# Thirty row gathers on eight slots instead of six chains, folded in two rounds, with the index list loaded first

## The chip, the cores and the metric

The kernel runs on the 8 cores of one Trainium2 chip, each core on its own eighth of the batch, with no exchange between them. The metric is the device time of the slowest core in microseconds. Before the change the median of three runs is 119.82 us (119.41 to 119.85).

## The reference

A small network reads two lists of 30 feature numbers for each of 2048 positions. With `ft_w` of 512 x 4476:

```python
feats = zeros((2048, 4476)).at[batch, indices].set(1.0)   # a number listed twice counts once
w, b = clip(feats_white @ ft_w.T, -1, 1), clip(feats_black @ ft_w.T, -1, 1)
h = relu(concatenate([w, b], axis=1) @ w1.T + b1)          # 1024 -> 512
h = relu(h @ w2.T + b2)                                    # 512 -> 256
h = relu(h @ w3.T + b3)                                    # 256 -> 128
out = h @ wo.T + bo                                        # 128 -> 1
```

## The kernel before

A core has 256 positions and two sides, so four blocks of 128 positions by 512 hidden units. Three of them are made by TensorE: VectorE and TensorE build a multi-hot matrix from the indices, and TensorE multiplies it with the 35 weight tiles of 128 features (as a high and a low part in float32r). The fourth block is made by the DMA queues: for each of the 30 places of the list, GpSimd issues one indirect DMA (L317) that fetches 128 rows of 512 float32, one row for each position, 256 KB in all, from the table `feature_rows`.

These 30 gathers run in `CHAINS = 6` chains of `STEPS = 5`. Chain c has its own tile `sums[c]`: its first gather writes it (plain), the four others add to it in the DMA (accumulating), and each waits until the one before it in its chain has landed (`gathered[c]`). GpSimd issues them step by step, six chains in turn. At the end VectorE adds the six tiles with five additions (L387), and clips the sum (L400). TensorE then transposes the block (L563, its fourth transpose, `turn(3)`) and goes on with the second layer (L587).

Before the gathers GpSimd has a chain of small instructions (L273 to L304) that compares the 30 numbers of a position with each other and sends the repeated ones to a row of zeros: it reads `listed`, loaded third on SyncE's queue, and leaves `rows_wanted`. Behind it GpSimd makes the high part of one pair of weight tiles (L309, `POOL_PAIR`).

Weight tiles come in 12 chunks on SyncE's queue into a ring of 16 tiles (`STAGE_RING`), 4 tiles or 1 MB in most chunks; chunks 2 and 3 come a second time on GpSimd's queue with a cast. Chunk 10 holds tiles 36 to 39, chunk 11 tiles 40 to 42. SyncE issues a chunk only when the low parts of the tiles whose places it takes have been made (`wait_low`). For each pair of tiles ScalarE makes the high part (L438), which from tile 12 on waits for TensorE to be done with the tile 12 before it, and VectorE subtracts it to get the low part (L228, `make_low`), in the order of the pairs. TensorE takes both parts of tiles 12 to 29 in order. So the work around the change is ordered by the order of instructions on each engine, and by these semaphores:

```python
for j in range(STEPS):
    for c in range(CHAINS):
        if j:
            pool.wait_ge(gathered[c], 16 * j)
```

Of the kernel before, what the change touches and what calls it, by code (L numbers as in the profile page):

```python
# [6 lines left out]
ACTIVE = 30  # L7
FEATURES = 4476
HIDDEN = 512
BATCH = 2048  # L10
TILE = 128
# [14 lines left out]
CHAINS = 6  # L26
STEPS = ACTIVE // CHAINS


# [34 lines left out]
HIGH_BEFORE = {16: 0}  # L64

POOL_PAIR = 1
# [15 lines left out]
def nnue_kernel(nc, indices, code_table, gather_indices, unit_matrix, weight_tiles, feature_rows, w2, w3,  # L82
# [4 lines left out]
    with ExitStack() as ctx:  # L87
# [31 lines left out]
        sums = [sb(f"sums{c}", [TILE, HIDDEN], F32) for c in range(CHAINS)]  # L119
# [58 lines left out]
        high_made_pool = sem("high_made_pool")  # L178
# [3 lines left out]
        gathered = [sem(f"gathered{c}") for c in range(CHAINS)]  # L182
        sum_steps = sem("sum_steps")
# [25 lines left out]
        def wait_low(engine, tile):  # L209
# [3 lines left out]
        rounded_pairs = [pair for pair in range(PAIRS)  # L213
                         if chunk_of[pair * PAIR] not in CAST_CHUNKS and pair != POOL_PAIR]

        def wait_high(engine, tile):
            if chunk_of[tile] in CAST_CHUNKS:
                engine.wait_ge(high_loaded[chunk_of[tile]], 16)
            elif tile // PAIR == POOL_PAIR:
                engine.wait_ge(high_made_pool, 1)  # L220
            else:
                engine.wait_ge(high_made, rounded_pairs.index(tile // PAIR) + 1)
# [11 lines left out]
        def _(sp):  # L234
            sp.dma_start(index[:, :], indices).then_inc(index_loaded, 16)
            sp.dma_start(low_codes, code_table[:, COUNTS:COUNTS + TILE, :]).then_inc(low_codes_loaded, 16)
            sp.dma_start(listed[:, :], gather_indices).then_inc(listed_loaded, 16)
# [18 lines left out]
            sp.wait_ge(gathered[CHAINS - 1], 16 * STEPS)  # L256
# [7 lines left out]
        def _(pool):  # L264
            nc.gpsimd.memset(zeros[:, :], 0.0).then_inc(warm_cleared, 1)  # L265
# [6 lines left out]
            pool.wait_ge(listed_loaded, 16)  # L272
            nc.gpsimd.tensor_copy(listed_float[:, :], listed[:, :]).then_inc(row_steps, 1)  # L273
# [8 lines left out]
            while left > 1:  # L282
# [6 lines left out]
                if left == CLIPPED_AT:  # L289
# [22 lines left out]
            for j in range(STEPS):  # L312
                for c in range(CHAINS):
                    if j:
                        pool.wait_ge(gathered[c], 16 * j)
                    pool.nop(nofuse=True)
                    nc.gpsimd.indirect_dma_start(  # L317
                        out=sums[c][:, :], out_offset=None, in_=feature_rows,
                        in_offset=bass.IndirectOffsetOnAxis(ap=rows_wanted[:, c * STEPS + j:c * STEPS + j + 1], axis=0),
                        compute_op=ALU.add if j else ALU.bypass).then_inc(gathered[c], 16)  # L320

        @block.vector
        def _(dve):
# [33 lines left out]

            for pair in range(EARLY_PAIRS):
                make_low(pair)
# [15 lines left out]
            def add_chains():  # L375
                added_at, distance = [0] * CHAINS, 1
                adds = []
                while distance < CHAINS:
                    adds += [(c, c + distance, distance) for c in range(0, CHAINS - distance, 2 * distance)]
                    distance *= 2  # L380
                for number, (to, source, distance) in enumerate(adds):
                    for c in (to, source):
                        if added_at[c]:
                            dve.wait_ge(sum_steps, added_at[c])
                        else:
                            dve.wait_ge(gathered[c], 16 * STEPS)
                    nc.vector.tensor_tensor(sums[to][:, :], sums[to][:, :], sums[source][:, :], ALU.add)\  # L387
                        .then_inc(sum_steps, 1)
# [308 lines left out]
```

## Time and profile before

| | us |
|---|---|
| median of three runs | 119.82 |
| span of the profiled execution, slowest core (6) | 118.0 |
| spans of the other cores | 115.5 to 117.9 |
| TensorE busy | 88.0 |
| GpSimd busy | 64.8 |
| VectorE busy | 59.6 |
| ScalarE busy | 39.9 |
| time in the kernel's queue of gathers, as a share of 16 DMA engines' span | 45.9% |

The span runs from the first to the last instruction of a core; what lies around it, 1.8 us up to the median, is in the time of a run but not in the trace. Times in rows are us from the span's start. A DMA has two times: that of its issue on the engine, and that of its landing, when its semaphore is complete.

### The profile page before, as it was taken

What the parts mean: (1) busy time and instruction counts of PE and PEld (TensorE: products, weight loads), DVE (VectorE), ACT (ScalarE), POOL (GpSimd) and SP (SyncE); (2) the same over time, 40 slices, a digit from 0 to 9 for tenths busy, and PEclk for the clock granted to TensorE, in tenths of its full rate; (3) what the DMA queues carried; (4) which work ended last, traced back from release to release, by engine and by line L of the source; (5) the groups of instructions that cost most, each with busy time, mean ns of one, the idle gap of its engine ahead of it and who ended that gap; (6) DMA issues with size and microseconds to landing.
All of it is one profiled execution on the core that took longest, in us unless ns stands there. A gap on an engine that the chain in (4) does not pass through costs nothing.

```text
span 118.0 us, 1282 instructions; the slowest of 8 cores (115.5 to 118.0 us)
## 1 busy us (share of the span) xinstructions
PE 88.0 (75%) x470; PEld 70.6 (60%) x470; DVE 59.6 (50%) x76; ACT 39.9 (34%) x57; POOL 64.8 (55%) x51
## 2 busy tenths in 40 slices
PE   5899995999999999999999999900000000699992
PEld 1367673677888888888888879900000000699990
DVE  0799999958959334528546646000000225570830
ACT  5078787472077060624653241200000000200624
POOL 6002999888877357558507878788787800000000
PEclk9999999599999999999999999998555555559999
DMA  3699798994999999999999998999999991500000
GB/s 90 109 278 303 182 293 246 286 364 147 311 199 243 283 301 326 340 317 322 301 269 210 179 153 139 156 122 164 126 149 135 138 156 37 206 0 0 0 0 6
DMA packets 7088, 22.37 MB, mean 190 GB/s; under 512 B 1208, under 2 KB 1705, under 8 KB 5673
## 3 DMA queue, kind: packets, MB, share of 16 engines
q0 software_dynamic: 4224, 9.96, 45.9%
q1 hardware_dynamic: 2722, 12.18, 33.2%
q10 hardware_dynamic: 135, 0.13, 0.4%
q8 instruction: 4, 0.07, 0.3%
q14 instruction: 3, 0.02, 0.1%
HBM read 22.28 MB, written 0.00 MB: 189 GB/s over the span
## 4 chain that ended last, share of the span: by engine, by line
DMA 46%; POOL 24%; PE 12%; issue 11%; POOLq 2%; DVE 2%; SPq 1%; ACT 1%; ACTq 0%; DVEq 0%
DMA sums<-feature_rows_dram,rows_wanted 38%; POOL sums L317 12%; DMA listed<-gather_indices_dram 8%; PE banks L587 7%; POOL marks L286 4%; POOLq L87 2%; POOL listed_float L273 2%; POOL marks L275 2%; PE banks L626 2%; DVE sums L387 1%; POOL marks L279 1%; PE banks L563 1%; POOL high_part L309 1%; POOL listed_float L301 1%; PE banks L617 1%
## 5 line engine op out<-in xcount | busy, mean ns | idle before, releaser
L317 POOL DMA_INDIRECT sums<-feature_rows_dram,rows_wanted x30 | 48.2, 1607 | 19.1 <-DMA sums<-feature_rows_dram,rows_wanted 12.5
L486 PE MATMUL banks<-high_part,multihot 128*128 128x512 f32 x105 | 34.7, 418 | 0.0
L228 DVE TENSOR_TENSOR low_part<-stage,high_part 128x1024 fp32r<-128x1024 f32 (+1 forms) x22 | 25.7, 1200 | 17.8 <-ACT high_part L438 15.7
L486 PE MATMUL banks<-low_part,multihot 128*128 128x512 f32 x105 | 29.4, 390 | 0.0
L438 ACT ACTIVATE high_part<-stage 128x1024 fp32r<-128x1024 f32 (+1 forms) x17 | 17.1, 1031 | 22.6 <-DMA stage<-weight_tiles_dram 14.2
L486 PEld LDWEIGHTS banks<-high_part,multihot 128*128 128x128 f32 x105 | 20.2, 195 | 4.0 <-ACT multihot L428 0.5
L486 PEld LDWEIGHTS banks<-low_part,multihot 128*128 128x128 f32 x105 | 19.7, 188 | 4.0
L563 PE MATMUL banks<-identity,sums 128*128 128x128 f32 x4 | 1.1, 435 | 24.6 <-DVE sums L400 24.6
L428 ACT ACTIVATE multihot<-banks 128x560 fp32r<-128x560 f32 x24 | 15.3, 638 | 8.3 <-PE banks L481 6.6
L481 PE MATMUL banks<-high_hot,low_hot 120*128 120x140 f16 x96 | 16.4, 306 | 1.8 <-DVE low_hot L345 1.7
L387 DVE TENSOR_TENSOR sums<-sums 128x512 f32<-128x512 f32 x5 | 3.4, 691 | 24.7 <-DMA sums<-feature_rows_dram,rows_wanted 24.7
L563 PEld LDWEIGHTS banks<-identity,sums 128*128 128x128 f32 x4 | 0.7, 216 | 24.8 <-DVE sums L400 24.8
L481 PEld LDWEIGHTS banks<-high_hot,low_hot 120*128 120x128 f16 x96 | 9.5, 121 | 7.9 <-DVE low_hot L345 4.9
L456 ACT ACTIVATE hidden_high<-banks 128x512 fp32r<-128x512 f32 x4 | 2.4, 598 | 34.5 <-PE banks L563 34.5
L345 DVE TENSOR_TENSOR low_hot<-codes,low 120x1024 f16<-120x1024 f16 (+1 forms) x13 | 11.2, 864 | 0.1
L345 DVE TENSOR_TENSOR high_hot<-codes,high 120x1120 f16<-120x1120 f16 (+1 forms) x13 | 10.5, 811 | 0.0
L587 PE MATMUL banks<-hidden_high,high_part 128*128 128x256 f32 x32 | 9.8, 319 | 0.0
L587 PE MATMUL banks<-hidden_high,low_part 128*128 128x256 f32 x32 | 9.4, 309 | 0.0
L504 PE MATMUL banks<-zeros 128*128 128x512 f16 x16 | 7.0, 530 | 1.3 <-POOL zeros L265 1.3
L587 PE MATMUL banks<-hidden_low,high_part 128*128 128x256 f32 x32 | 7.7, 302 | 0.0
L587 PEld LDWEIGHTS banks<-hidden_high,high_part 128*128 128x128 f32 x32 | 7.1, 222 | 0.0
L587 PEld LDWEIGHTS banks<-hidden_high,low_part 128*128 128x128 f32 x32 | 7.0, 219 | 0.0
(43 smaller groups left out, 56.1 us busy)
## 6 DMA issues: line engine op xcount, KB each, us to landing
stage<-weight_tiles_dram SPq DMA_DIRECT2D x9, 1024.0 KB, 13.9
high_part<-weight_tiles_dram POOLq DMA_DIRECT2D x2, 1024.0 KB, 10.8
stage<-weight_tiles_dram SPq DMA_DIRECT2D x2, 512.0 KB, 5.6
stage<-weight_tiles_dram SPq DMA_DIRECT2D x1, 768.0 KB, 13.1
w_sb<-w_dram SPq DMA_DIRECT2D x1, 512.0 KB, 3.6
sums<-feature_rows_dram,rows_wanted POOLq DMA_INDIRECT x30, 7.1
codes<-codes_dram ACTq DMA_DIRECT2D x1, 131.2 KB, 2.9
w_sb<-w_dram SPq DMA_DIRECT2D x1, 128.0 KB, 4.0
```

The costliest lines, as they stand in the source:

```text
L228: return engine.tensor_tensor(low_part[:, in_ring(pair, RING), :], stage[:, in_ring(pair, STAGE_RING), :], high_part[:, in_ring(pair, RING ...
L286: nc.gpsimd.tensor_tensor(marks[:, :, 0:half], marks[:, :, 0:half], marks[:, :, left - half:left], ALU.mult).then_inc(row_steps, 1)
L317: nc.gpsimd.indirect_dma_start(out=sums[c][:, :], out_offset=None, in_=feature_rows, in_offset=bass.IndirectOffsetOnAxis(ap=rows_wanted[:, ...
L345: last = nc.vector.tensor_tensor(hot[:, slots, :, :], table.unsqueeze(1).to_broadcast(shape), wanted[:, quads].rearrange("p (g q) -> p g q ...
L387: nc.vector.tensor_tensor(sums[to][:, :], sums[to][:, :], sums[source][:, :], ALU.add)\
L428: nc.scalar.activation(multihot[:, :, g * GROUP_COLUMNS:(g + 1) * GROUP_COLUMNS].rearrange("p h (q b) -> p h q b", b=QUAD), count_ring[:, ...
L438: nc.scalar.activation(high_part[:, in_ring(pair, RING), :], stage[:, in_ring(pair, STAGE_RING), :], ACT.Copy).then_inc(high_made, 1)
L481: last = nc.tensor.matmul(count_ring[:, g % COUNT_RING, q, 0:COUNTS], low_hot[:, g % HOT_RING, :, q], high_hot[:, g % HOT_RING, :, q], sta ...
L486: return nc.tensor.matmul(transform[:, b, :], multihot[:, tile, b * TILE:(b + 1) * TILE], part[:, tile % RING, :], start=tile == FIRST_ORD ...
L504: nc.tensor.matmul(transform[:, 0, :], zeros[:, 0:TILE], zeros[:, :], start=True, stop=True)
L563: last = nc.tensor.transpose(turned[i % 2][:, m * TILE:(m + 1) * TILE], source[:, m * TILE:(m + 1) * TILE], identity[:, :])
L587: last = nc.tensor.matmul(layer1[:, t, 0:ROWS], part[:, tile % RING, t * TILE:(t + 1) * TILE], hidden[:, side, m, :], stop=final, start=si ...
```

## The change

The 30 gathers go to 8 slots of one tile `sums` (128 x 8 x 512) in two rounds. Round one: 8 plain gathers, then 8 accumulating ones, one to each slot. VectorE then folds the eight slots to two (2048 columns, then 1024 columns), ahead of the low part of pair 13, and GpSimd waits for both folds before gather 16. Round two: 6 plain gathers to slots 2 to 7, then 8 accumulating ones to slots 0 to 7. At the end VectorE folds 8 slots to 1 in three additions (2048, 1024 and 512 columns) and clips. Plain gathers are 14 instead of 6, accumulating ones 16 instead of 24.

The index list moves from third on SyncE's queue to first on ScalarE's. Gather 0 is issued as soon as the list has landed, with the numbers as they are (the first of a list can't repeat an earlier one). The high part of pair 1 moves from GpSimd to ScalarE, ahead of its 21st `multihot` instruction.

```diff
-CHAINS = 6
-STEPS = ACTIVE // CHAINS
+SLOTS = 8
+FIRST_ROUND = 2 * SLOTS
+KEPT = 2
+GATHER_PLAN = [(slot, again) for again in (False, True) for slot in range(SLOTS)]
+GATHER_PLAN += [(slot, False) for slot in range(KEPT, SLOTS)] + [(slot, True) for slot in range(SLOTS)]
+FOLDS = 2
+LAST_FOLDS = 3
...
-HIGH_BEFORE = {16: 0}
-POOL_PAIR = 1
+HIGH_BEFORE = {16: 0, 20: 1}
+FIRST_FOLD_BEFORE = 13
...
-            sp.dma_start(listed[:, :], gather_indices).then_inc(listed_loaded, 16)
...
-            sp.wait_ge(gathered[CHAINS - 1], 16 * STEPS)
+            sp.wait_ge(gathered[SLOTS - 1], 16 * 4)
...
             pool.wait_ge(listed_loaded, 16)
+            gather(0, listed)
...
-            wait_loaded(pool, POOL_PAIR)
-            nc.gpsimd.tensor_copy(high_part[:, in_ring(POOL_PAIR, RING), :],
-                                  stage[:, in_ring(POOL_PAIR, STAGE_RING), :]).then_inc(high_made_pool, 1)
...
+            for number in range(1, ACTIVE):
+                slot, again = GATHER_PLAN[number]
+                before = sum(slot == other for other, _ in GATHER_PLAN[:number])
+                if before and again:
+                    pool.wait_ge(gathered[slot], 16 * before)
+                if number == FIRST_ROUND:
+                    pool.wait_ge(slots_added, FOLDS)
+                gather(number, rows_wanted)
...
+            def fold(first_round, left, folds):
+                if left == SLOTS:
+                    for slot in range(SLOTS):
+                        turns = sum(slot == other for other, _ in GATHER_PLAN[:FIRST_ROUND if first_round else ACTIVE])
+                        dve.wait_ge(gathered[slot], 16 * turns)
+                if folds:
+                    dve.wait_ge(slots_added, folds)
+                nc.vector.tensor_tensor(sums[:, 0:left // 2, :], sums[:, 0:left // 2, :], sums[:, left // 2:left, :],
+                                        ALU.add).then_inc(slots_added, 1)
+
             for pair in range(EARLY_PAIRS):
+                if pair == FIRST_FOLD_BEFORE:
+                    fold(True, SLOTS, 0)
+                    fold(True, SLOTS // 2, 1)
                 make_low(pair)
...
             clip(2)
-            add_chains()
-            dve.wait_ge(sum_steps, CHAINS - 1)
+            fold(False, SLOTS, FOLDS)
+            fold(False, SLOTS // 2, FOLDS + 1)
+            fold(False, SLOTS // 4, FOLDS + 2)
+            dve.wait_ge(slots_added, FOLDS + LAST_FOLDS)
...
+            act.dma_start(listed[:, :], gather_indices).then_inc(listed_loaded, 16)
             act.dma_start(high_codes, code_table[:, 0:COUNTS, :]).then_inc(high_codes_loaded, 16)
```

On GpSimd's queue, where the list of 30 numbers is first used, there stood before:

```order
L265 MEMSET zeros 128x512
L268 DMA high_part<-weight_tiles_dram 128x2048 x2
L273 CAST listed_float<-listed 128x30 [waits listed_loaded]
L275 ISA
L275 TENSOR_TENSOR marks<-listed_float 128x900 [waits row_steps]
```

and there stands now:

```order
L276 MEMSET zeros 128x512
L279 DMA high_part<-weight_tiles_dram 128x2048 x2
L271 DMA sums<-feature_rows_dram,listed 128x512 [waits listed_loaded]
L285 CAST listed_float<-listed 128x30
L287 ISA
L287 TENSOR_TENSOR marks<-listed_float 128x900 [waits row_steps]
```

The gather out of `listed` stands ahead of the chain that makes `rows_wanted`. Behind that chain, where the gathers begin, GpSimd had before:

```order
L304 TENSOR_SCALAR rows_wanted<-listed_float 128x30 [waits row_steps]
L309 CAST high_part<-stage 128x1024 [waits chunk1_loaded,row_steps]
L317 DMA sums<-feature_rows_dram,rows_wanted 128x512 x6
L317 DMA sums<-feature_rows_dram,rows_wanted 128x512 [waits gathered0]
L317 DMA sums<-feature_rows_dram,rows_wanted 128x512 [waits gathered1]
L317 DMA sums<-feature_rows_dram,rows_wanted 128x512 [waits gathered2]
L317 DMA sums<-feature_rows_dram,rows_wanted 128x512 [waits gathered3]
```

and has now, from the last instruction of the chain to the start of the second round:

```order
L316 TENSOR_SCALAR rows_wanted<-listed_float 128x30 [waits row_steps]
L271 DMA sums<-feature_rows_dram,rows_wanted 128x512 [waits row_steps]
L271 DMA sums<-feature_rows_dram,rows_wanted 128x512 x6
L271 DMA sums<-feature_rows_dram,rows_wanted 128x512 [waits gathered0]
L271 DMA sums<-feature_rows_dram,rows_wanted 128x512 [waits gathered1]
...
L271 DMA sums<-feature_rows_dram,rows_wanted 128x512 [waits gathered6]
L271 DMA sums<-feature_rows_dram,rows_wanted 128x512 [waits gathered7]
L271 DMA sums<-feature_rows_dram,rows_wanted 128x512 [waits slots_added]
L271 DMA sums<-feature_rows_dram,rows_wanted 128x512 x5
L271 DMA sums<-feature_rows_dram,rows_wanted 128x512 [waits gathered0]
```

The cast is gone, and one gather waits for `slots_added`. On VectorE, in the run of subtractions that make the low parts, there stood before:

```order
L228 TENSOR_TENSOR low_part<-stage,high_part 128x1024 [waits chunk5_loaded,high_made] x2
L228 TENSOR_TENSOR low_part<-stage,high_part 128x1024 [waits chunk6_loaded,high_made] x2
L228 TENSOR_TENSOR low_part<-stage,high_part 128x1024 [waits chunk7_loaded,high_made] x2
L228 TENSOR_TENSOR low_part<-stage,high_part 128x1024 [waits chunk8_loaded,high_made] x2
L228 TENSOR_TENSOR low_part<-stage,high_part 128x1024 [waits chunk9_loaded,high_made] x2
```

and stands now:

```order
L232 TENSOR_TENSOR low_part<-stage,high_part 128x1024 [waits chunk6_loaded,high_made] x2
L232 TENSOR_TENSOR low_part<-stage,high_part 128x1024 [waits chunk7_loaded,high_made]
L373 TENSOR_TENSOR sums<-sums 128x2048 [waits gathered4,gathered5,gathered3,gathered6,gathered2,gathered7,gathered1,gathered0]
L373 TENSOR_TENSOR sums<-sums 128x1024 [waits slots_added]
L232 TENSOR_TENSOR low_part<-stage,high_part 128x1024 [waits chunk7_loaded,high_made]
L232 TENSOR_TENSOR low_part<-stage,high_part 128x1024 [waits chunk8_loaded,high_made] x2
```

The two folds stand between the low parts of pairs 12 and 13, both of chunk 7; the first of them waits for all eight slots.

## Rows read from the trace of the kernel before

**Rows 1.** The chain that ended last: start us, us, what; slowest core.

```profile
1.64 9.46 DMA listed<-gather_indices_dram
...
31.56 12.45 DMA sums<-feature_rows_dram,rows_wanted
...
44.05 0.70 issue
44.75 19.51 DMA sums<-feature_rows_dram,rows_wanted
...
65.01 6.89 DMA sums<-feature_rows_dram,rows_wanted
...
92.68 5.92 DMA sums<-feature_rows_dram,rows_wanted
...
99.30 0.70 DVE sums L387
...
100.74 0.44 DVE sums L400
```

**Rows 2.** TensorE in order of time, around tile 26 and after its last wait.

```profile
59.16 0.84 PE L486 MATMUL banks<-low_part,multihot 128*128 128x512 f32 x3
...
101.22 1.11 PE L563 MATMUL banks<-identity,sums 128*128 128x128 f32 x4 [24.55 <-DVE sums L400]
```

**Rows 3.** Engines' busy time in two stretches: PE, PEld, DVE, ACT, POOL; clock, DMA share, GB/s.

```profile
20.30:30.00 9.70, 9.65 (x50) 6.97 (x49) 8.07 (x10) 4.91 (x8) 8.57 (x11) 0.82 0.80 265
...
52.75:64.30 11.55, 11.55 (x53) 9.56 (x52) 7.16 (x6) 5.72 (x6) 6.26 (x4) 1.00 1.07 282
```

**Rows 4.** GpSimd in order of time: start us, us, line, operation, idle before.

```profile
11.15 2.33 POOL L273 CAST listed_float<-listed 128x30 f32<-128x30 int32 x1 [8.53 <-DMA listed<-gather_indices_dram]
...
25.47 0.29 POOL L304 TENSOR_SCALAR rows_wanted<-listed_float 128x30 int32<-128x30 f32 x1
...
27.04 2.04 POOL L317 DMA_INDIRECT sums<-feature_rows_dram,rows_wanted  x1 [0.17 <-issue]
...
33.79 0.94 POOL L317 DMA_INDIRECT sums<-feature_rows_dram,rows_wanted  x1 [0.30 <-issue]
35.04 1.01 POOL L317 DMA_INDIRECT sums<-feature_rows_dram,rows_wanted  x1 [0.31 <-issue]
...
53.52 2.53 POOL L317 DMA_INDIRECT sums<-feature_rows_dram,rows_wanted  x1 [0.69 <-issue]
...
90.83 1.54 POOL L317 DMA_INDIRECT sums<-feature_rows_dram,rows_wanted  x1 [0.30 <-issue]
92.68 1.54 POOL L317 DMA_INDIRECT sums<-feature_rows_dram,rows_wanted  x1 [0.30 <-issue]
```

**Rows 5.** VectorE in order of time, runs of one instruction merged.

```profile
26.90 5.77 DVE L228 TENSOR_TENSOR low_part<-stage,high_part 128x1024 fp32r<-128x1024 f32 x5 [1.63 <-POOL high_part L309]
34.00 5.30 DVE L228 TENSOR_TENSOR low_part<-stage,high_part 128x1024 fp32r<-128x1024 f32 x4 [1.33 <-ACT high_part L438]
...
48.53 2.36 DVE L228 TENSOR_TENSOR low_part<-stage,high_part 128x1024 fp32r<-128x1024 f32 x2 [2.96 <-ACT high_part L438]
53.41 2.36 DVE L228 TENSOR_TENSOR low_part<-stage,high_part 128x1024 fp32r<-128x1024 f32 x2 [2.52 <-ACT high_part L438]
```

**Rows 6.** DMA issues by line: KB each, median us to landing.

```profile
index<-indices_dram SPq DMA_DIRECT2D x1, 45.0 KB, 2.7
```

**Rows 7.** Landing of the first gather, issued at 27.04.

```profile
DMA to landing us min/median/max: 9.7/9.7/9.7
```

**Rows 8.** Landing of the sixth gather, issued at 36.35.

```profile
DMA to landing us min/median/max: 16.4/16.4/16.4
```

**Rows 9.** SyncE's issue of weight chunk 10, in order of time.

```profile
45.65 0.33 SPq L248 DMA_DIRECT2D stage<-weight_tiles_dram  x1
```

**Rows 10.** Landing of that chunk.

```profile
DMA to landing us min/median/max: 14.6/14.6/14.6
```

More of the change, by code:

```diff
@@ L25 @@
 COLUMNS = len(BLOCKS) * TILE
-CHAINS = 6
-STEPS = ACTIVE // CHAINS
+SLOTS = 8
[3 more added lines that the diff above has]
+GATHER_PLAN += [(slot, False) for slot in range(KEPT, SLOTS)] + [(slot, True) for slot in range(SLOTS)]
+assert len(GATHER_PLAN) == ACTIVE
+FOLDS = 2
+LAST_FOLDS = 3
 QUAD = 4
@@ L118, in nnue_kernel @@
         rows_wanted = sb("rows_wanted", [TILE, ACTIVE], I32)
-        sums = [sb(f"sums{c}", [TILE, HIDDEN], F32) for c in range(CHAINS)]
+        sums = sb("sums", [TILE, SLOTS, HIDDEN], F32)
         identity = sb("identity", [TILE, TILE], F32)
@@ L177, in nnue_kernel @@
         high_made = sem("high_made")
-        high_made_pool = sem("high_made_pool")
         low_made = sem("low_made")
@@ L181, in nnue_kernel @@
         row_steps = sem("row_steps")
-        gathered = [sem(f"gathered{c}") for c in range(CHAINS)]
-        sum_steps = sem("sum_steps")
+        gathered = [sem(f"gathered{c}") for c in range(SLOTS)]
+        slots_added = sem("slots_added")
         sums_clipped = sem("sums_clipped")
@@ L210, in wait_low @@
             engine.wait_ge(low_made, tile // PAIR + 1)
-        rounded_pairs = [pair for pair in range(PAIRS)
-                         if chunk_of[pair * PAIR] not in CAST_CHUNKS and pair != POOL_PAIR]
+        rounded_pairs = [pair for pair in range(PAIRS) if chunk_of[pair * PAIR] not in CAST_CHUNKS]
         def wait_high(engine, tile):
@@ L218, in wait_high @@
                 engine.wait_ge(high_loaded[chunk_of[tile]], 16)
-            elif tile // PAIR == POOL_PAIR:
-                engine.wait_ge(high_made_pool, 1)
             else:
@@ L264, in _, with gather @@
         def _(pool):
+            def gather(number, rows):
+                slot, again = GATHER_PLAN[number]
+                pool.nop(nofuse=True)
+                nc.gpsimd.indirect_dma_start(
+                    out=sums[:, slot, :], out_offset=None, in_=feature_rows,
+                    in_offset=bass.IndirectOffsetOnAxis(ap=rows[:, number:number + 1], axis=0),
+                    compute_op=ALU.add if again else ALU.bypass).then_inc(gathered[slot], 16)
             nc.gpsimd.memset(zeros[:, :], 0.0).then_inc(warm_cleared, 1)
@@ L306, in _ @@
             pool.wait_ge(row_steps, steps + 4)
-            wait_loaded(pool, POOL_PAIR)
-            nc.gpsimd.tensor_copy(high_part[:, in_ring(POOL_PAIR, RING), :],
-                                  stage[:, in_ring(POOL_PAIR, STAGE_RING), :]).then_inc(high_made_pool, 1)
[L312 to L320, printed above, removed]
+            for number in range(1, ACTIVE):
+                slot, again = GATHER_PLAN[number]
+                before = sum(slot == other for other, _ in GATHER_PLAN[:number])
[4 more added lines that the diff above has]
+                gather(number, rows_wanted)
         @block.vector
@@ L372, in clip @@
                                         ALU.min, ALU.max).then_inc(transform_clipped, 1)
[L375 to L388, printed above, removed]
-                    added_at[to] = number + 1
             clip(0)
@@ L397, in _ @@
             clip(2)
-            add_chains()
-            dve.wait_ge(sum_steps, CHAINS - 1)
-            nc.vector.tensor_scalar(sums[0][:, :], sums[0][:, :], 1.0, -1.0, ALU.min, ALU.max).then_inc(sums_clipped, 1)
+            fold(False, SLOTS, FOLDS)
+            fold(False, SLOTS // 2, FOLDS + 1)
+            fold(False, SLOTS // 4, FOLDS + 2)
+            dve.wait_ge(slots_added, FOLDS + LAST_FOLDS)
+            nc.vector.tensor_scalar(sums[:, 0, :], sums[:, 0, :], 1.0, -1.0, ALU.min, ALU.max).then_inc(sums_clipped, 1)
             make_hidden0_low(2)
@@ L554, in turn @@
                     pe.wait_ge(sums_clipped, 1)
-                    source = sums[0]
+                    source = sums[:, 0, :]
                 else:
```

## The prediction

> **What bounds the kernel now.** I read the chain of waits first, from its end. TensorE's last 15 us begin at 101.22, when the transposes of the gathered block start; the row gives 24.55 us of idle time before them [rows 2]. So nothing that TensorE does between 30 and 76 sets the end. Ahead of it the chain is one long train of gathers: the index list lands at 1.64 + 9.46 = 11.1, GpSimd works out `rows_wanted` until 25.47 + 0.29 = 25.8, the first gather is issued at 27.04, the last at 92.68, and that one lands 5.92 later at 98.6; three additions and a clip follow [rows 1, 4].
>
> The train has three speeds. While weights stream beside it, it goes by landings. The first plain gather lands at 27.04 + 9.7 = 36.7, the third at 31.56 + 12.45 = 44.0, the sixth at 36.35 + 16.4 = 52.75 [rows 1, 7, 8]: (52.75 - 44.0) / 3 = 2.9 us per plain gather. The ninth lands at 44.75 + 19.51 = 64.26 [rows 1], so three accumulating ones took 11.5 us, 3.84 each; the DMA share in that stretch is 1.07 [rows 3], the engines are full. Then the weights are in, and the backlog drains: the fifteenth lands at 65.01 + 6.89 = 71.9 [rows 1], six in 7.64 us, 1.27 each. From there on it goes by GpSimd's issue, one accumulating gather per 92.68 - 90.83 = 1.85 us [rows 4].
>
> **The change, part by part.** *Earlier start.* The list is now the first load of ScalarE's queue. I take the time of the load that is first on SyncE's today, 2.7 us [rows 6]: it lands near 3.5 instead of 11.1. GpSimd then issues gather 0 out of the unfiltered column (0.94 to 2.04 us [rows 4], and 0.3 ahead of what follows), and runs the same chain from the cast of the list to `rows_wanted`, 25.8 - 11.15 = 14.6 us [rows 4]: 3.5 + 1.5 + 0.3 + 14.6 = 19.9. GpSimd's own cast of a weight pair goes to ScalarE, where it lies under TensorE's slack. Gather 1 is issued near 20.3, 6.7 us earlier than the first one now. Before it, gather 0 has the queue to itself behind the two casting loads.
>
> *When the first round lands (T).* VectorE's fold waits for sixteen gathers, eight plain and eight accumulating. With the speeds of today: gather 1 at 20.3 + 9.7 = 30.0; six plain ones at 2.9 bring 47.4; accumulating ones at 3.84 until the weights are in. Chunk 10 of the weights lands at 45.65 + 14.6 = 60.3 [rows 9, 10]; chunk 11 waits for the low part of pair 13, which now stands behind the fold, so it doesn't compete. (60.3 - 47.4) / 3.84 = 3.4 gathers; the other 4.6 at 1.27 take 5.9: T = 66.2, say 66. Lower bound: gather 1 lands after only 5.92, as the last one does, both rates under weights are a fifth better (2.3 and 3.1), as if the share of 0.80 between 20.3 and 30 [rows 3] were to be had, and the weights are in 2 us sooner: 26.2 + 13.8 = 40.0, then 5.9 gathers to 58.3 and 2.1 at 1.27, so 61. Upper bound: the spacing (44.0 - 36.7) / 2 = 3.6 for plain gathers: 51.6, then 2.3 at 3.84 and 5.7 at 1.27: 67.5, and 68.5 if draining costs 1.45.
>
> *The barrier.* This is the new wait, on two engines. VectorE reaches pair 13 after pair 12, at 48.53 + 1.18 = 49.7 [rows 5], and stands until T; behind it are eight subtractions. TensorE wants the low part of tile 26 at 59.16 [rows 2] and stops about 11.7 us; its 17.5 us of work from there to 76.7 then end near 70.9 + 17.5 = 88, near 91 with a clock that has fallen, still ahead of the sums. I cost that at nothing. GpSimd has issued gather 15 long before T and waits for both folds. A fold of 2048 columns: the 512 form takes 0.70 [rows 1], the 1024 form 1.15 to 1.18 (5.77/5, 2.36/2) [rows 5], so 0.5 more per 512: 2.2 to 2.3; the fold of 1024 is 1.2. With 0.1 for each start that is 3.7, and GpSimd needs 0.70 after a wait before a gather starts [rows 1]: gather 16 starts at T + 4.4.
>
> *Second round.* Fourteen gathers from there, six plain and eight accumulating. Here the rows show something that the averages hide. A plain gather takes 0.94 at 33.79, and 1.01 at 35.04, but 2.04 at 27.04, and the first three are 33.79 - 27.04 = 6.75 apart over three, 2.25 each [rows 4]. VectorE ran five subtractions without a gap from 26.90 to 32.67, and began its next at 34.00, after the 0.94 gather had started [rows 5]. The accumulating gather at 53.52 takes 2.53 against 1.54, and VectorE's subtraction of 1.18 had begun at 53.41, 0.11 before it [rows 4, 5]: it looks as if a gather's issue waits for the subtraction that is running, 0.99 there. After the fold VectorE has just such a run: the high parts of pairs 13 to 18 were made while it stood, six subtractions of 1.17, from T + 3.7 to T + 10.7. So three plain gathers at 2.25, three at 1.27 (0.95 + 0.30 and a little), 10.6 together; then eight accumulating ones, the last of them 7 x 1.85 = 13.0 after the first. It starts at T + 4.4 + 10.6 + 13.0 = T + 28.0 and lands 5.9 later, at T + 33.9. Chunk 11 beside it is 768 KB; it goes under the issue's pace. The eight slots hide the landings: a slot comes round again after more than 7 us.
>
> The Trainium skill (SBUF — State Buffer, section "Who interferes with whom") says that the second of VectorE and GpSimd to start blocks for the whole instruction, but infers that a subtraction of two SBUF operands doesn't hold up a gather's descriptors. The row of 53.52 speaks for the first and against that inference. By the inference the sum would be 3 us shorter; that is the first rival below.
>
> *Tail.* Now the last landing at 98.6 is followed by TensorE at 101.22, 2.6 us. After it there come folds of 2.25, 1.2 and 0.7 and the clip of 0.44 [rows 1], with starts 4.8 us: 2.2 more.
>
> **Sum.** TensorE restarts at T + 33.9 + 4.8 = T + 38.7 = 104.7, where it was 101.22: +3.5 us. The rest, cold clock and all, is the same work after as long a pause. The span of 118.0 becomes 121.5; the runs of before have a median of 119.82, 1.8 above that span, so 123.3 us. Put the other way, the change breaks even at T = 62.5. It issues 8 gathers as plain ones (0.6 us saved on each of them) and starts 6.7 us earlier, but empties the pipe once in the middle, where the second round can't start until the first is wholly in.
>
> **The rivals.** (a) *No interference after the fold*: gathers 16 to 18 take 0.95, not 2.25 less 0.3. Then 3 x 0.98 = 2.9 us come off: T + 35.8 = 101.8, +0.6, 120.4 us. For it speaks 1.01 at 35.04 beside the subtractions of 34.00 [rows 4, 5], against it 53.52. Chance 0.15.
> (b) *The first round lands early, and the change is faster.* Today the DMA share is only 0.80 between 20.3 and 30 [rows 3], when hardly a gather is in flight, and nothing says that the 9.7 us of the first landing come back. If the early gathers fill that idle time, T goes toward the lower bound of 61: 61 + 38.7 = 99.7, -1.5, 118.3 us. It decides below T = 62.5. Against it: the share is 1.07 ahead of the point where the round must finish, and at 66 ten gathers are in today (64.26 + 1.27), where sixteen must be. Chance 0.17.
> (c) *The list doesn't come early.* It took 9.46 us for 15 KB while the two casting loads ran [rows 1]; if ScalarE's place in line doesn't mend that, gather 1 starts 0.6 us after today's 27.04 and T is about 69: 107.7, +6.5, 126.3 us. Against it: the first load of a queue lands in 2.7, before those loads have descriptors out. Chance 0.08. A milder form is that the codes, second on ScalarE's queue now, take the list's place as the late load; that costs TensorE up to 7 us of its slack and the end nothing.
> My forecast, T of 64 to 68 with the interference, has 0.57 (121.5 to 125.3 us); 0.03 are for things unseen.
>
> **Numbers.** Runs of this kernel differ by 0.4%, so 0.5% or 0.6 us is what can be told from no change. Faster: most of (b), and a little of (a), 0.17. Same: half of (a), the edge of (b) and of the forecast, 0.13. Slower: the rest, 0.70. The range leaves out the lower half of (b) and (c): 119.4 to 125.4.
>
> **What would show it.** In the profile after: the list's landing near 3.5 and gather 1 near 20; VectorE idle from about 50 until T, the first wide fold starting at T near 66 and lasting 2.25; TensorE idle at tile 26 for some 11 us; gathers 16 to 18 at about 2 us each, the next three near 1; eight accumulating ones 1.85 apart; TensorE's restart 4.8 after the last landing. T decides most, then the length of gathers 16 to 18. I am wrong if T is under 62.5, or if accumulating gathers go faster than 1.85 apart once they are issued into an emptier queue.

## The result and the profile after

The changed kernel takes 120.92 us (median of 4, 120.43 to 122.24) against 119.61 for the kernel before (median of 4); the ratio is 1.0114, with an interval of 1.0061 to 1.0168. It is slower, by 1.1%, where 123.3 us (2.9%) was forecast. The profiled execution has a span of 119.3 us on its slowest core, core 2, and took 121.1. The longest of the four counts as a slow run, and the ratio is of the other three.

The page of the changed kernel, GpSimd's busy tenths and the DMA engines' in 40 slices of 3 us:

```profile
POOL 6798868777888870000000588778778100000000
...
DMA  4899999999999999999910197369899945000000
```

GpSimd is idle from the 16th slice to the 22nd, and the DMA engines have a hole from the 21st to the 23rd: the pipe has run empty. The chain that ended last, on core 2 as all rows of this section (start us, us, what):

```profile
0.73 2.10 DMA listed<-gather_indices_dram
...
16.39 9.39 DMA sums<-feature_rows_dram,rows_wanted
...
25.95 7.09 DMA sums<-feature_rows_dram,rows_wanted
...
42.87 19.28 DMA sums<-feature_rows_dram,rows_wanted
...
62.28 2.30 DVE sums L373
...
64.60 1.24 DVE sums L373
...
65.88 0.73 issue
...
91.31 5.71 DMA sums<-feature_rows_dram,rows_wanted
```

The list lands at 2.83 (before: 11.1 [rows 1]). Gather 1 lands at 16.39 + 9.39 = 25.78, gather 7, the last plain one of the round, at 25.95 + 7.09 = 33.04, and the last of the sixteen at 42.87 + 19.28 = 62.15: that is T, forecast at 66. The first folds of the other cores start between 60.4 and 63.8. GpSimd in order of time, the rows that answer to [rows 4]:

```profile
4.71 0.24 POOL L285 CAST listed_float<-listed 128x30 f32<-128x30 int32 x1
...
14.94 0.66 POOL L316 TENSOR_SCALAR rows_wanted<-listed_float 128x30 int32<-128x30 f32 x1
16.39 1.27 POOL L271 DMA_INDIRECT sums<-feature_rows_dram,rows_wanted  x1 [0.79 <-POOL rows_wanted L316]
17.97 1.45 POOL L271 DMA_INDIRECT sums<-feature_rows_dram,rows_wanted  x1 [0.30 <-issue]
...
42.87 1.54 POOL L271 DMA_INDIRECT sums<-feature_rows_dram,rows_wanted  x1 [0.30 <-issue]
66.62 1.22 POOL L271 DMA_INDIRECT sums<-feature_rows_dram,rows_wanted  x1 [22.20 <-DVE sums L373]
68.14 1.94 POOL L271 DMA_INDIRECT sums<-feature_rows_dram,rows_wanted  x1 [0.30 <-issue]
70.39 1.94 POOL L271 DMA_INDIRECT sums<-feature_rows_dram,rows_wanted  x1 [0.30 <-issue]
72.63 1.96 POOL L271 DMA_INDIRECT sums<-feature_rows_dram,rows_wanted  x1 [0.30 <-issue]
74.90 1.96 POOL L271 DMA_INDIRECT sums<-feature_rows_dram,rows_wanted  x1 [0.30 <-issue]
77.16 0.95 POOL L271 DMA_INDIRECT sums<-feature_rows_dram,rows_wanted  x1 [0.30 <-issue]
78.41 1.57 POOL L271 DMA_INDIRECT sums<-feature_rows_dram,rows_wanted  x1 [0.30 <-issue]
...
91.31 1.54 POOL L271 DMA_INDIRECT sums<-feature_rows_dram,rows_wanted  x1 [0.30 <-issue]
```

The chain from the cast to `rows_wanted` takes 4.71 to 15.60, 10.9 us, where it took 14.6. The last gather of the first round is issued at 42.87, and the next one at 66.62, with 22.20 us of idle time between. The six plain gathers of the second round fill 66.62 to 78.41: one of 1.22, four of 1.94 to 1.96, one of 0.95. VectorE, to be read beside [rows 5]:

```profile
48.93 1.23 DVE L232 TENSOR_TENSOR low_part<-stage,high_part 128x1024 fp32r<-128x1024 f32 x1 [2.06 <-ACT high_part L446]
62.28 3.55 DVE L373 TENSOR_TENSOR sums<-sums 128x2048 f32<-128x2048 f32 x2 [12.12 <-DMA sums<-feature_rows_dram,rows_wanted]
65.75 8.03 DVE L232 TENSOR_TENSOR low_part<-stage,high_part 128x1024 fp32r<-128x1024 f32 x7
...
97.23 4.28 DVE L373 TENSOR_TENSOR sums<-sums 128x2048 f32<-128x2048 f32 x3 [15.07 <-DMA sums<-feature_rows_dram,rows_wanted]
```

It reaches the fold at 48.93 + 1.23 = 50.16, waits 12.12 us, folds for 3.55, and has seven subtractions in a row from 65.75 to 73.78, which is where the long gathers lie. TensorE, as in [rows 2]:

```profile
67.02 1.65 PE L494 MATMUL banks<-low_part,multihot 128*128 128x512 f32 x3 [4.47 <-DVE low_part L232]
...
102.03 1.11 PE L571 MATMUL banks<-identity,sums 128*128 128x128 f32 x4 [15.82 <-DVE sums L407]
```

The stop at tile 26 ends at 67.02 and is 4.47 us long, where 11.7 was forecast. And three stretches of the changed kernel, then one of the kernel before (columns as in [rows 3]: us, busy times, clock, DMA share, GB/s):

```profile
20.00:30.00 10.00, 10.00 (x66) 7.33 (x64) 8.21 (x12) 9.07 (x15) 8.17 (x7) 1.00 0.98 314
102.00:107.00 5.00, 4.97 (x24) 4.97 (x25) 3.08 (x4) 0.60 (x1) 0.00 (x0) 0.50 0.00 0
107.00:119.00 12.00, 10.06 (x78) 9.23 (x77) 3.31 (x10) 3.76 (x10) 0.00 (x0) 0.96 0.01 1
```

```profile
106.00:118.00 12.00, 9.72 (x79) 8.89 (x77) 3.33 (x10) 3.76 (x10) 0.00 (x0) 1.00 0.00 1
```

TensorE restarts at 102.03, 0.8 us later than before. The other 0.5 us of the longer span lies behind it: 17.3 us to the end, where there were 16.8. TensorE had stood idle from 86.2, 15.8 us, and the granted clock is at half (1.2 GHz) through the whole of 102 to 107. It comes back to full within the stretch after (mean 0.96), while in the kernel before the last 12 us have it throughout (1.00): 0.04 of 12 us is 0.5 us, by which the tail is longer. It differs from core to core: the others of the changed kernel take 15.9 to 17.3 us from there to their end.

### The profile page after: what moved, and what is told of

Read it like the earlier page. It is cut to its first block, busy times and chain, and to the rows that moved or that the text cites. A ratio compares the mean times of both kernels' runs of the same rounds, so it can differ in the third digit from the quotient of the medians.

```text
span 119.3 us, 1279 instructions; the slowest of 8 cores (115.6 to 119.3 us)
## 1 busy us (share of the span) xinstructions
PE 90.5 (76%) x470; PEld 71.8 (60%) x470; DVE 63.5 (53%) x76; ACT 40.3 (34%) x58; POOL 58.9 (49%) x50
## 4 chain that ended last, share of the span: by engine, by line
DMA 42%; POOL 24%; PE 12%; issue 11%; DVE 7%; POOLq 2%; ACT 1%; ACTq 0%; DVEq 0%
DMA sums<-feature_rows_dram,rows_wanted 40%; POOL sums L271 15%; PE banks L595 8%; DVE sums L373 7%; POOL marks L298 3%; DMA listed<-gather_indices_dram 2%; POOLq L95 2%; PE banks L634 2%; POOL marks L287 1%; POOL marks L291 1%; PE banks L571 1%; PE banks L625 1%; PE banks L644 1%; POOL listed_float L310 1%; POOL rows_wanted L316 1%
## 5 line engine op out<-in xcount | busy, mean ns | idle before, releaser
L271 POOL DMA_INDIRECT sums<-feature_rows_dram,rows_wanted x29 | 46.0, 1588 | 31.2 <-DVE sums L373 22.2
L494 PE MATMUL banks<-low_part,multihot 128*128 128x512 f32 x105 | 30.4, 401 | 4.5 <-DVE low_part L232 4.5
L446 ACT ACTIVATE high_part<-stage 128x1024 fp32r<-128x1024 f32 (+1 forms) x18 | 18.4, 1033 | 28.4 <-PE banks L494 19.3
L494 PEld LDWEIGHTS banks<-low_part,multihot 128*128 128x128 f32 x105 | 20.4, 195 | 9.1 <-DVE low_part L232 4.9
L373 DVE TENSOR_TENSOR sums<-sums 128x2048 f32<-128x2048 f32 (+2 forms) x5 | 7.7, 1545 | 27.3 <-DMA sums<-feature_rows_dram,rows_wanted 27.2
L436 ACT ACTIVATE multihot<-banks 128x560 fp32r<-128x560 f32 x24 | 14.8, 640 | 10.8 <-PE banks L489 9.9
L353 DVE TENSOR_TENSOR high_hot<-codes,high 120x1120 f16<-120x1120 f16 (+1 forms) x13 | 11.5, 884 | 3.3 <-DMA codes<-codes_dram 2.0
L571 PE MATMUL banks<-identity,sums 128*128 128x128 f32 x4 | 1.1, 434 | 15.8 <-DVE sums L407 15.8
L353 DVE TENSOR_TENSOR low_hot<-codes,low 120x1024 f16<-120x1024 f16 (+1 forms) x13 | 9.9, 761 | 0.0
L512 PE MATMUL banks<-zeros 128*128 128x512 f16 x16 | 8.0, 590 | 1.3 <-POOL zeros L276 1.3
## 6 DMA issues: line engine op xcount, KB each, us to landing
stage<-weight_tiles_dram SPq DMA_DIRECT2D x9, 1024.0 KB, 12.9
```

The costliest lines, as they stand in the source:

```text
L271: nc.gpsimd.indirect_dma_start(out=sums[:, slot, :], out_offset=None, in_=feature_rows, in_offset=bass.IndirectOffsetOnAxis(ap=rows[:, num ...
L353: last = nc.vector.tensor_tensor(hot[:, slots, :, :], table.unsqueeze(1).to_broadcast(shape), wanted[:, quads].rearrange("p (g q) -> p g q ...
L373: nc.vector.tensor_tensor(sums[:, 0:left // 2, :], sums[:, 0:left // 2, :], sums[:, left // 2:left, :], ALU.add).then_inc(slots_added, 1)
L436: nc.scalar.activation(multihot[:, :, g * GROUP_COLUMNS:(g + 1) * GROUP_COLUMNS].rearrange("p h (q b) -> p h q b", b=QUAD), count_ring[:, ...
L446: nc.scalar.activation(high_part[:, in_ring(pair, RING), :], stage[:, in_ring(pair, STAGE_RING), :], ACT.Copy).then_inc(high_made, 1)
L494: return nc.tensor.matmul(transform[:, b, :], multihot[:, tile, b * TILE:(b + 1) * TILE], part[:, tile % RING, :], start=tile == FIRST_ORD ...
```

## The experiments

All are measured against the kernel before, on the same chip as they. Each edit is shown against the kernel it changes, which is named.

**The early start alone.** From the kernel before:

```diff
-            sp.dma_start(listed[:, :], gather_indices).then_inc(listed_loaded, 16)
...
+            act.dma_start(listed[:, :], gather_indices).then_inc(listed_loaded, 16)
             act.dma_start(high_codes, ...)
```

> The kernel before (six chains, no rounds, GpSimd's cast where it was) with one edit: the index list is the first load of ScalarE's queue. Theory A (the early start is worth much, and the changed kernel gives it back at its barrier): the first gather starts near 18 to 20 instead of 27, the plain ones land in the stretch where the DMA engines have room, so when the weights are in (near 62) more gathers have landed and GpSimd's last stretch at 1.85 us per gather is shorter: last landing 88 to 92 instead of 98.6, time 110 to 113 us. Rival B (the start is worth little, because weights hold the gathers back until 62 whatever the start): last landing 96 to 98, time 117 to 119.5 us.

113.54 us, ratio 0.9473 (0.9435 to 0.9511). GpSimd's first and last gather, on the slowest core:

```profile
18.35 1.38 POOL L316 DMA_INDIRECT sums<-feature_rows_dram,rows_wanted  x1 [0.17 <-issue]
...
88.58 1.54 POOL L316 DMA_INDIRECT sums<-feature_rows_dram,rows_wanted  x1 [0.30 <-issue]
```

The first one is 8.7 us earlier than at 27.04, the last one 4.1 us earlier on this core, the slowest of its execution by 1.2 us; the medians differ by 5.9 us (119.39 to 113.54). The last landing is at 94.6 on this core, where theory A gave 88 to 92, and the time is 0.5 us above its range of 110 to 113; rival B (117 to 119.5) is far off. So the list alone gains 5.9 us, and needs nothing of the rest.

**No second round.** From the changed kernel:

```diff
-GATHER_PLAN += [(slot, False) for slot in range(KEPT, SLOTS)] + [(slot, True) for slot in range(SLOTS)]
+GATHER_PLAN += [(slot % SLOTS, True) for slot in range(ACTIVE - FIRST_ROUND)]
...
-FOLDS = 2
+FOLDS = 0
...
-                if number == FIRST_ROUND:
-                    pool.wait_ge(slots_added, FOLDS)
...
-                if pair == FIRST_FOLD_BEFORE:
-                    fold(True, SLOTS, 0)
-                    fold(True, SLOTS // 2, 1)
```

> The changed kernel without its second round: 8 plain gathers and 22 accumulating ones on the eight slots, no fold in the middle and no wait of GpSimd for it; list first, gather 0 early and the three folds at the end stay. Theory A: near 64 sixteen gathers have landed and 24 are issued, so six remain to be issued at 1.85 us each, the last landing is near 82 to 86, the tail 4.9 us, time 105 to 109 us. Rival C (it is the number of accumulating gathers that costs: eight more of them at 0.6 to 0.9 us more each, with the barrier worth only the 4.4 us between T and the next gather): time 120 to 124 us.

107.6 us, ratio 0.9015 (0.8949 to 0.9082): theory A. GpSimd, gathers 16, 19 and 29:

```profile
44.30 1.54 POOL L271 DMA_INDIRECT sums<-feature_rows_dram,rows_wanted  x1 [0.27 <-issue]
...
51.52 1.54 POOL L271 DMA_INDIRECT sums<-feature_rows_dram,rows_wanted  x1 [1.61 <-DMA sums<-feature_rows_dram,rows_wanted]
...
78.37 1.54 POOL L271 DMA_INDIRECT sums<-feature_rows_dram,rows_wanted  x1 [0.27 <-issue]
```

Gather 16 is issued at 44.30, not 66.62, though it accumulates into a slot that must have landed first. While weights stream, gathers go out as landings allow, those from 19 to 23 waiting 1.6 to 2.6 us; the last starts at 78.37, 12.9 us earlier than in the changed kernel. TensorE follows:

```profile
89.13 1.12 PE L565 MATMUL banks<-identity,sums 128*128 128x128 f32 x4 [7.79 <-DVE sums L401]
```

**The wait alone, put back** into that kernel, with no fold and no second set of plain gathers:

```diff
+                if number == FIRST_ROUND:
+                    for other in range(SLOTS):
+                        pool.wait_ge(gathered[other], 16 * 2)
                 gather(number, rows_wanted)
```

> The kernel without the second round (8 plain and 22 accumulating gathers, folds only at the end) with one wait put back: GpSimd issues gather 16 only when all sixteen gathers before it have landed. No fold in the middle, nothing waits on VectorE. Theory A (the wait itself is the cost, since GpSimd needs 1.85 us per gather and loses the time in which it could have issued eight of them ahead): gather 16 starts near 65, the last of fourteen starts 13 x 1.85 = 24 us later, lands near 95 and the time is 117.5 to 119.5 us, 10 to 12 above the kernel without the wait. Rival D (the folds, VectorE's subtractions and the held weight chunk cost the rest, and the wait only a part): time 110 to 114 us.

120.28 us, ratio 1.0049 (1.0012 to 1.0086). The wait alone costs 12.7 us between the two medians, which are of two chips, and 12.4 by the two ratios; 10 to 12 was expected, and the time is 0.8 us above theory A's range of 117.5 to 119.5. Rival D (110 to 114) falls.

```profile
43.13 1.54 POOL L271 DMA_INDIRECT sums<-feature_rows_dram,rows_wanted  x1 [0.30 <-issue]
65.00 1.54 POOL L271 DMA_INDIRECT sums<-feature_rows_dram,rows_wanted  x1 [20.33 <-DMA sums<-feature_rows_dram,rows_wanted]
...
90.15 1.54 POOL L271 DMA_INDIRECT sums<-feature_rows_dram,rows_wanted  x1 [0.30 <-issue]
```

This also prices the rest of the second round. From its gather 16 to the last there are 90.15 - 65.00 = 25.15 us with fourteen accumulating gathers, and 91.31 - 66.62 = 24.69 in the changed kernel, with six plain and eight accumulating. The six plain ones saved 0.5 us in all, and the folds that made room for them took 3.6. Against that, the first round landed 2 us later here, at 64.1 instead of 62.2. Nothing holds back the last chunk of weights in this kernel: SyncE issues it at 51.1, and at 67.0 in the changed one. That this is the reason wasn't tried by itself; the kernel with the later fold, below, points the same way.

**The list late again.** The changed kernel with the list in third place on SyncE's queue:

```diff
+            sp.dma_start(listed[:, :], gather_indices).then_inc(listed_loaded, 16)
...
-            act.dma_start(listed[:, :], gather_indices).then_inc(listed_loaded, 16)
```

> The changed kernel with the index list back in third place on SyncE's queue. Theory A: gathers start near 27, the first round lands 4 to 7 us later than 62, and all behind the barrier moves by as much: time 124 to 127 us. Rival B (weights hold the first round back whatever the start): the first round lands at 63 to 65, time 121.5 to 123 us.

125.8 us, ratio 1.0544 (1.0493 to 1.0596). VectorE's first fold:

```profile
67.48 3.55 DVE L374 TENSOR_TENSOR sums<-sums 128x2048 f32<-128x2048 f32 x2 [21.39 <-DMA sums<-feature_rows_dram,rows_wanted]
```

This is inside the 124 to 127 of theory A. Gather 1 started at 28.78 here, 12.4 us later than at 16.39, and the round landed 5.2 us later, at 67.4 instead of 62.2: less than half of a later start reaches T. The two parts of the change, each undone by itself, give +4.9 us (list) and -13.3 us (second round).

**The fold later.** `FIRST_FOLD_BEFORE = 18` instead of 13 in the changed kernel.

> The changed kernel with the fold ahead of the low part of pair 18 instead of pair 13: three subtractions are left behind the fold instead of eight, TensorE isn't held at tile 26, and chunk 11 of the weights comes while the first round is still in flight. If a gather's issue waits for VectorE's running subtraction, only gathers 17 and 18 take about 1.95 and the others 0.95, so the six plain ones take 9 to 10 us instead of 11.8. If it doesn't, they keep their lengths. Chunk 11 moves the first round's landing later by 1 to 2 us. Net, by theory A with interference: 119 to 121 us; without interference: 122 to 123 us.

120.57 us, ratio 1.0105 (1.006 to 1.015), the same as the changed kernel. Gathers 16, 17, 18 and 22 on GpSimd:

```profile
69.80 1.22 POOL L271 DMA_INDIRECT sums<-feature_rows_dram,rows_wanted  x1 [24.61 <-DVE sums L373]
71.29 1.97 POOL L271 DMA_INDIRECT sums<-feature_rows_dram,rows_wanted  x1 [0.27 <-issue]
73.53 0.95 POOL L271 DMA_INDIRECT sums<-feature_rows_dram,rows_wanted  x1 [0.27 <-DMA sums<-feature_rows_dram,rows_wanted]
...
78.89 1.57 POOL L271 DMA_INDIRECT sums<-feature_rows_dram,rows_wanted  x1 [0.27 <-DMA sums<-feature_rows_dram,rows_wanted]
```

The round landed at 65.4, 3.2 us later, more than the 1 to 2 expected; the six plain gathers took 9.1 us instead of 11.8. Both signs came, and cancel, so this run alone weighs little. One gather is long (1.97) beside three subtractions, where two were expected; that is less interference and not none. TensorE no longer stops at tile 26.

**Copies instead of subtractions** behind the fold, for pairs 13 to 20 of the changed kernel. It leaves the subtraction of the high part out for those pairs.

```diff
-                subtract_high(nc.vector, pair).then_inc(low_made, 1)
+                if FIRST_FOLD_BEFORE <= pair < EARLY_PAIRS:
+                    nc.vector.tensor_copy(low_part[:, in_ring(pair, RING), :],
+                                          stage[:, in_ring(pair, STAGE_RING), :]).then_inc(low_made, 1)
+                else:
+                    subtract_high(nc.vector, pair).then_inc(low_made, 1)
```

> The changed kernel with VectorE's subtractions for pairs 13 to 20, those behind the fold, replaced by copies of the staged weights (one operand, so the low parts of tiles 26 to 41 are wrong values): the second round's work is otherwise the same. If a gather's issue waits for any instruction that VectorE is in, gathers 17 to 19 still take 1.3 to 1.6. If it is the second operand that matters, they take 0.95. If it waits until VectorE pauses, the first ones are longer than 1.95.

One execution, 116.97 us. GpSimd's gathers 16 to 18 and 22, and VectorE beside them:

```profile
67.07 1.28 POOL L271 DMA_INDIRECT sums<-feature_rows_dram,rows_wanted  x1 [23.12 <-DVE sums L377]
68.65 1.05 POOL L271 DMA_INDIRECT sums<-feature_rows_dram,rows_wanted  x1 [0.30 <-issue]
70.01 1.01 POOL L271 DMA_INDIRECT sums<-feature_rows_dram,rows_wanted  x1 [0.30 <-issue]
...
75.07 1.62 POOL L271 DMA_INDIRECT sums<-feature_rows_dram,rows_wanted  x1 [0.30 <-issue]
```

```profile
66.20 4.02 DVE L365 CAST low_part<-stage 128x1024 fp32r<-128x1024 f32 x6
```

Beside six copies the gathers take 1.05 and 1.01 us, then 0.94, and the six plain ones 8.0 us. Beside subtractions they took 11.8. T was 62.7, within 0.5 us of the changed kernel's, and the folds took the same 3.55, so VectorE's subtractions cost the second round 3.8 us on the core shown. Over the eight cores the six plain gathers take 9.6 to 11.8 us in the changed kernel and 7.9 to 8.4 here.

It isn't the second operand that makes the difference. These are the VectorE instructions that were running when a gather started: beside gather 17 of the changed kernel (68.14), beside the 1.01 of the kernel before at 35.04 [rows 4], and beside the copies' gather at 68.65:

```profile
68.02 1.22 DVE L232 TENSOR_TENSOR low_part<-stage,high_part 128x1024 fp32r<-128x1024 f32 x1
```

```profile
34.00 1.23 DVE L228 TENSOR_TENSOR low_part<-stage,high_part 128x1024 fp32r<-128x1024 f32 x1 [1.33 <-ACT high_part L438]
```

```profile
68.00 0.87 DVE L365 CAST low_part<-stage 128x1024 fp32r<-128x1024 f32 x1
```

They end at 69.24, 35.23 and 68.87, and the gathers 0.84, 0.82 and 0.83 us after that, at 70.08, 36.05 and 69.70. So a gather's issue waits for what is left of the instruction that is running, a copy as well as a subtraction, and the short gathers are those that start when little is left (0.2 us in the last two). Over all cores of every kernel here but the one with a first round of twelve, 289 of the 290 plain gathers that started inside such a subtraction with 0.1 us or more of it left ended 0.75 to 1.0 us behind it, and so did all 30 that started inside such a copy. Copies help because they are shorter (0.67 us against 1.15) and sooner done.

**A first round of twelve.** The changed kernel with 8 plain and 4 accumulating gathers, then 6 plain and 12 accumulating.

> The changed kernel with a first round of 12 gathers (8 plain, 4 accumulating) and a second of 18 (6 plain, 12 accumulating): the same 14 and 16, the same folds in the same place of VectorE's queue, but the round ends while weights still stream, near 51 (core 4 landed its twelfth gather at 51.0), so that gathers 12 and on are issued 11 us earlier. Theory A: second round issued from 55.5, six plain ones 9 to 12 us, twelve accumulating ones 1.85 apart, last start near 86.5, last landing 92 to 93, time 114.5 to 117 us. Rival D (an emptied pipe costs the same wherever it is): time 119.5 to 121.5 us.

Inconclusive: ten executions gave 115.61 to 121.52 us, median 119.42, with no ratio to be had. In the profiled execution core 1 had folded by 55.4 and issued gather 12 at 56.16, and ended at 112.5; core 0's round landed 4 us later, and it ended at 119.2. In the execution of 115.61 us, inside theory A's 114.5 to 117, no core took more than 113.8; in the nine others the slowest core took 116.3 to 119.7, and four of their times lie in rival D's 119.5 to 121.5. The changed kernel's cores took 115.6 to 119.3. So the same wait, placed where weights still stream, may be cheaper on most cores, but that isn't shown, and the slowest core keeps the time.

**More slots, no wait.** The kernel without a second round, with thirteen slots:

```diff
+EXTRA = 5
...
-GATHER_PLAN = [(slot, again) for again in (False, True) for slot in range(SLOTS)]
-GATHER_PLAN += [(slot % SLOTS, True) for slot in range(ACTIVE - FIRST_ROUND)]
+GATHER_PLAN = [(slot, False) for slot in range(SLOTS + EXTRA)]
+GATHER_PLAN += [(slot % SLOTS, True) for slot in range(17)]
...
```

The part left out has VectorE add slots 8 to 12 together ahead of pair 18, and into slot 1 ahead of the last folds.

> The kernel without a second round, with thirteen slots: 13 plain gathers, then 17 accumulating ones on slots 0 to 7; VectorE adds slots 8 to 12 together ahead of pair 18 and adds them in before the last fold. It asks what plain gathers are worth without a barrier. Plain ones took 2.9 us beside weights and accumulating ones 4.2, so five more plain ones let 1.5 more gathers land before the weights are in; the last stretch is issued at 1.85 us by GpSimd in both. Theory A: last landing 80 to 83 instead of 84, time 104 to 107 us. Rival C (plain gathers are worth 0.6 us each and more in the sum): 101 to 103.5 us.

107.66 us (106.33 to 109.64). In the two executions of 108.97 and 109.64 one core took 3 us and more over the next; the two others took 106.33 and 106.34, inside theory A's 104 to 107 and 1.3 us below the eight slots' 107.6, which is of another chip. Rival C (101 to 103.5) falls. On the profiled execution's slowest core the last gather landed by 79.2, 4.8 us earlier than with eight slots, and the last additions of VectorE started only at 84.3: other work had become the bound, and the time gained little of what the five plain gathers bought.

**Depth alone.** `CHAINS = 10` instead of 6, three gathers in each, first on top of the early list, then in the kernel before with nothing else. It also makes four more gathers plain, at 0.6 us of issue less for each.

> The kernel before with the list first on ScalarE's queue and ten chains of three instead of six of five: 10 plain and 20 accumulating gathers, ten in flight, nine narrow additions at the end, no barrier, GpSimd's cast kept. If what counts is how many gathers are issued ahead while weights stream (theory A), it ends its gathers 5 to 8 us before the six chains with the list first (113.5 us): 105.5 to 109 us. If the depth is worth nothing (rival E) and the kernel without a second round was quick for another reason, its early gather 0 or its wide folds: 112 to 114 us.

107.63 us, ratio 0.8996 (0.8911 to 0.9082). The last gather on GpSimd:

```profile
79.63 1.54 POOL L316 DMA_INDIRECT sums<-feature_rows_dram,rows_wanted  x1 [0.30 <-issue]
```

> The kernel before with ten chains of three and nothing else: the list stays third on SyncE's queue, gathers start near 27. Theory A: four more are in flight and four more are plain, so at the weights' end about 18 are issued instead of 14: 4 x 1.85 = 7 us less, 111 to 114 us. Rival E: 118 to 120 us.

112.11 us, ratio 0.9385 (0.9321 to 0.9448). First and last gather:

```profile
27.01 2.04 POOL L317 DMA_INDIRECT sums<-feature_rows_dram,rows_wanted  x1 [0.17 <-issue]
...
81.78 1.54 POOL L317 DMA_INDIRECT sums<-feature_rows_dram,rows_wanted  x1 [0.27 <-issue]
```

Theory A in both; rival E falls. With the start unchanged at 27.01, the last issue goes from 92.68 to 81.78, 10.9 us earlier, of which the four plain gathers can be 2.4; the rest goes with more gathers in flight. The last landing is then 7.6 us behind the last issue, and the last gathers land 1.3 us apart: it is the landings that set the end here, and no longer the issue. With one line changed, `CHAINS`, the kernel before gains 6%; with the list first as well, 10%, about as much as the best kernels here.

## Why the prediction was right and wrong

The side was right and the mechanism was the one shown: the change starts its gathers early and loses that, and more, at the wait in its middle. The size was wrong by more than half, through the first term of the sum.

- *The list near 3.5, gather 1 near 20.3.* Half right: 2.83, but gather 1 at 16.39. GpSimd's chain took 10.9 us instead of 14.6. I had carried its length over from a stretch where its first cast took 2.33 us [rows 4]; it takes 0.24 now, and the whole is shorter when it runs from 4.7 to 15.6. The reason wasn't tried, but the traces have VectorE idle from 3.4 to 5.5 around the short cast, and at work without a pause from 9.6 to 16.1 around the long one.
- *T = 66.* This step failed, and it carries the error: T was 62.2, 3.8 us less. Inside it two rates were wrong, in opposite directions. Plain gathers were to land one per 2.9 us, the eighth at 47.4; they landed one per 1.2 us, (33.04 - 25.78) / 6, the eighth at 33.04. The 2.9 came from a stretch in which weights filled the DMA engines; from 20 to 30 the gathers used room that was there, the share going from 0.80 [rows 3] to 0.98 and the rate from 265 to 314 GB/s. The accumulating ones then took (62.15 - 33.04) / 8 = 3.6 us each where I had 2.35 on average, since nearly all of them ran beside weights. So 14 us of head start became 4. The prediction's own sign of being wrong, T under 62.5, came. Rival (b) named this, with a chance of 0.17, and T came to lie 0.3 below the point at which it was to decide; yet the kernel wasn't faster, as (b) had it, since that point itself was off (below).
- *From T to gather 16, 4.4 us.* Right: 62.15 to 66.62, 4.47, with folds of 2.30 and 1.24.
- *Gathers behind the fold at 2.25 apart.* Right in kind: 2.25, 2.24 and 2.27 apart are in the rows. One more was held than I had counted and the first was short, so the six took 11.8 us, not 10.6. How many are held hangs on where each start falls in a subtraction: over the eight cores the six take 9.6 to 11.8 us, in the middle 10.7, so the size was right for a middling core and the slowest one was above it. Rival (a) falls, and what spoke for it, 1.01 at 35.04, started 0.19 us before its subtraction ended. The Trainium skill (SBUF — State Buffer, "Who interferes with whom") has the second of the two engines block for the instruction, and infers that a two-operand subtraction spares descriptor writing. The trace agrees with the block where VectorE's instruction runs first: the gather at 68.14 ended 0.84 us behind the subtraction. The measurement decides against the inference: 1.94 us for that gather, 0.95 with VectorE quiet.
- *Eight accumulating gathers, 13.0 us from the first to the last, and 5.9 to land.* 12.9 and 5.7.
- *Tail of 4.8 us.* The last landing, 91.31 + 5.71 = 97.02, to 102.03: 5.0.
- *TensorE's stop at tile 26 costs nothing.* Right, as its last wait is 15.8 us long. The stop itself was 4.5 us and not 11.7, since TensorE came to that tile only at 62.6, where it had been there at 59.16 before, and the fold was done sooner.
- *The work after the restart is the same.* 0.5 us longer, by the later return of the clock. Not foreseen.

Together: -3.8 for T, +1.2 for the six plain gathers, and the small terms cancel to less than 0.1: 104.7 becomes 102.1, where 102.03 was measured. The forecast span of 121.5 becomes 121.5 - 2.7 + 0.5 = 119.3. The break-even of T = 62.5 was itself too kind by 1.2, nearly all of it the six plain gathers: at T = 62.2 the restart was 0.8 us late.

What I also undervalued, though it moved no number of the forecast, is the other side of the wait: in the comparison with the kernel before, I priced the earlier start only through T; by itself, without rounds, it is worth 5.9 us of time, and the wait alone costs 12.4 to 12.7.

## What to carry to other kernels

When one engine must issue each of many transfers and its issue is what limits the last stretch, count how many it has issued at the moment the other traffic ends. A wait that lets it issue nothing for 22 us costs what it could have issued in that time, not the few us of work behind the wait. Here that was eight gathers: the kernel without the wait had issued gathers 16 to 23 by 66.45, when the changed one issued gather 16. Try more buffers in flight before rounds: `CHAINS = 10` gave 6% where two rounds gave a loss. And take a rate from the stretch in which the work will run, with the other traffic that is there, not from the stretch in which it runs today.

## What the runs showed of the hardware that was not expected

A gather's issue on GpSimd takes 0.95 us with VectorE quiet (plain), or 1.54 (accumulating). If VectorE is in a copy or a subtraction between SBUF tiles when it starts, it ends 0.8 us (plain) or 1.4 us (accumulating) behind the end of that instruction: 1.94 to 1.97 in most of a run of subtractions of 128 x 1024 elements, up to 2.53 for an accumulating one [rows 4]. The instructions of VectorE that start later don't hold it up, and the subtractions weren't slowed: seven in 8.03 us, 1.15 each. Of the eight copies three took 0.83 to 0.89 us instead of 0.69, each with a gather's issue beside it. VectorE's instructions that read PSUM didn't hold a gather up: the one at 78.41 took its 1.57 us although it started inside a clip that ran from 78.19 to 78.88.

The index list, 15 KB, lands 2.1 us after its issue as the first load of ScalarE's queue, and 9.46 us after it as the third of SyncE's [rows 1], when GpSimd had issued two loads of 1 MB from 1.29 us on.
